# Three attention fronts rebuilt as one pipeline per batch, with stores of 2 KB rows and an earlier first load

### What is the reference?

```python
def _layernorm(x, axis=-1, eps=1e-05):
    m = jnp.mean(x, axis=axis, keepdims=True)
    v = jnp.var(x, axis=axis, keepdims=True)
    return (x - m) / jnp.sqrt(v + eps)
...
qkv = (x @ Wqkv + bqkv).reshape(B, L, 3, n_heads, head_dim)      # a
scores = jnp.einsum('bqhd,bkhd->bhqk', q, k) / math.sqrt(head_dim)
scores = scores + slopes[None, :, None, None] * bias[None, None]
...
scores = jnp.einsum('bhsd,bhtd->bhst', q, k) / jnp.sqrt(...)     # b
scores = scores * decay
...
x_centered = xh - jnp.mean(xh, axis=1, keepdims=True)            # c
corr = jnp.einsum('bthd,bThd->bhtT', x_centered, x_centered)
corr = jax.nn.softmax(corr, axis=-1)
out = jnp.einsum('bhtT,bThd->bthd', corr, xh)
...
x = x + _L0_attn_a_ref(_layernorm(x), ...)
x = x + _L0_ffn_ref(_layernorm(x), ...)
x = x + _L0_attn_b_ref(_layernorm(x), ...)
x = x + _L0_ffn_ref(_layernorm(x), ...)
x = x + _L1_attn_a_ref(_layernorm(x), ...)
x = x + _L1_ffn_ref(_layernorm(x), ...)
x = x + _L1_attn_b_ref(_layernorm(x))                            # c
x = x + _L1_ffn_ref(_layernorm(x), ...)
```

### What does the change do?

Layer norm and projection (a, b: `norm_and_project`) or centring (c: `norm_and_centre`) become one block, which does the steps for one batch of 1024 tokens after the other, with two batches in flight. A unit is now 1024 tokens of q or k, so a store has rows of 2 KB and there are half as many in a and b (24 and 48; c keeps 24). Each part is stored when it is ready, not with the third. The rests overwrite the full values. The loads of the first group (batch 0) are issued after the stores of batch 1 (a, b) or 2 (c) instead of behind all stores. In b the decay tables are made between the first batch's turn and its first part. In c the centring and the shifts' last multiplication move from VectorE to ScalarE and the third parts from VectorE to GpSimd. The weights of a and b are fetched in the same block. The attention itself is the same.

```diff
-def project_qkv(nc, tag, XT, w_qkv, b_qk, b_v, V, parts_dram, ...):
+def norm_and_project(nc, tag, X, w, V, parts_dram, ..., fetch, damp=None, prepare=None):
+    VERS = 1 if damp is None else 2
+    UNITS = 2 * VERS
+    RING = 2 * UNITS
...
+        # TensorE
+            turn(0)
+            pe.wait_ge(weights_in, 1)
+            project(0, 0)
+            project(0, 1)
+            for s in range(BATCH):
+                more = s + 1 < BATCH
+                if more:
+                    turn(s + 1)
+                values(s, 0)
+                if more:
+                    project(s + 1, 0)
+                norms(s)
+                values(s, 1)
+                if more:
+                    project(s + 1, 1)
...
+        # VectorE
+            mean(0)
+            mean(1)
+            normalise_step(0)
+            dve.wait_ge(weights_in, 1)
+            for s in range(BATCH):
+                take(s, 0)
+                take(s, 1)
+                if damp is not None:
+                    if s == 0:
+                        dve.wait_ge(prepared, 1)
+                    damped(s, 0)
+                    damped(s, 1)
+                if s + 1 < BATCH:
+                    normalise_step(s + 1)
+                for i in range(UNITS):
+                    rest_of(s, i)
+                bias_values(s, 0)
+                if s >= 1:
+                    longest(s - 1)
+                if s + 2 < BATCH:
+                    mean(s + 2)
+                bias_values(s, 1)
+            longest(BATCH - 1)
...
+        # ScalarE
+            spread(0)
+            spread(1)
+            keep_turned(0)
+            if prepare:
+                act.wait_ge(weights_in, 1)
+                prepare(act).then_inc(prepared, 1)
+            for s in range(BATCH):
+                first_part(s, 0)
+                first_part(s, 1)
+                square_of(s, 0)
+                square_of(s, 1)
+                for i in range(2, UNITS):
+                    first_part(s, i)
+                if s + 1 < BATCH:
+                    keep_turned(s + 1)
+                for i in range(UNITS):
+                    second_part(s, i)
+                if s + 2 < BATCH:
+                    spread(s + 2)
...
         # SyncE
-            for x in range(SPLITS):
...
-                sp.wait_ge(part3, x + 1)
-                for part in range(3):
...
-            for b in range(RING):
-                sp.wait_ge(stored[b], 16 * 3 * (SPLITS // RING))
-            operands.load(sp, 0, 0)
+            fetch(sp)
+            sp.sem_inc(weights_in, 1)
+            for s in range(BATCH):
+                for part, done in enumerate((part1, part2, part3)):
+                    for i in range(UNITS):
...
+                        sp.wait_ge(done, x + 1)
+                        sp.dma_start(parts_dram[v, which, :, slot * HD:(slot + 1) * HD, s * SEQ:(s + 1) * SEQ],
+                                     parts[:, x % RING, part, :]).then_inc(stored[x % RING], 16)
+                if s == 1:
+                    for b in range(UNITS):
+                        sp.wait_ge(stored[b], 16 * 3)
+                    operands.load(sp, 0, 0)
+            for b in range(RING):
+                sp.wait_ge(stored[b], 16 * 3 * 2)
...
-def centre_and_split(nc, tag, XT, parts_dram, shift_dram, head_of, operands):
+def norm_and_centre(nc, tag, X, XN, parts_dram, shift_dram, head_of, operands, ident):
...
+        # ScalarE
+            spread(0)
+            spread(1)
+            for s in range(BATCH):
+                centre(s)
+                first_part(s)
+                square_of(s)
+                second_part(s)
+                norms(s)
+                if s >= 1:
+                    shifts(s - 1)
+                if s + 2 < BATCH:
+                    spread(s + 2)
+            shifts(BATCH - 1)
...
+        # SyncE
+            for s in range(BATCH):
+                for part, done in enumerate((part1, part2, part3)):
+                    sp.wait_ge(done, s + 1)
...
+                if s >= 1:
+                    store_shift(s - 1)
+                if s == 2:
+                    sp.wait_ge(shift_stored[0], 16)
+                    operands.load(sp, 0, 0)
+            store_shift(BATCH - 1)
```

More of the change, by code:

```diff
@@ L189, with norm_and_project @@
 WIN = 2 * SEQ - P
[L192 to L197, removed]
+def norm_and_project(nc, tag, X, w, V, parts_dram, scale, head_of, ident, safe, wide, operands, fetch,
+                     damp=None, prepare=None):
     VERS = 1 if damp is None else 2
-    SPLITS = UNITS * VERS
-    RING = 4
-    BURSTS = UNITS // 4
+    UNITS = 2 * VERS
+    RING = 2 * UNITS
+    HALF_TILES = TPB // 2
     with ExitStack() as stack:
         kk = Kit(nc, stack)
[L204 to L208, removed]
+        XN = kk.sb(f"{tag}_XN", [P, 2, TPB, D])
+        XT = kk.sb(f"{tag}_XT", [P, 2, SEQ])
+        square = kk.sb(f"{tag}_square", [P, TPB, D])
+        neg_mean = kk.sb(f"{tag}_neg_mean", [P, TILES])
+        var = kk.sb(f"{tag}_var", [P, TILES])
+        std = kk.sb(f"{tag}_std", [P, TILES])
+        rstd = kk.sb(f"{tag}_rstd", [P, TILES])
+        eps = kk.sb(f"{tag}_eps", [P, 1])
+        full = kk.sb(f"{tag}_full", [P, RING, SEQ])
+        parts = kk.sb(f"{tag}_parts", [P, RING, 3, SEQ], BF16)
+        squares = kk.sb(f"{tag}_squares", [P, 2, SEQ])
+        longest2 = kk.sb(f"{tag}_longest2", [P, BATCH])
         longest_row = kk.sb(f"{tag}_longest_row", [P, 1])
@@ L230, in project_qkv, with turn, project, values @@
         block = stack.enter_context(nc.Block())
+        cut = [slice(TPB * s, TPB * (s + 1)) for s in range(BATCH)]
         @block.tensor
         def _(pe):
[L234 to L237, removed]
+            def turn(s):
+                pe.wait_ge(normed, s + 1)
+                if s >= 1:
+                    pe.wait_ge(xt_out, s)
+                for t in range(TPB):
+                    last = pe.transpose(turned_ps[:, t, :], XN[:, s % 2, t, :], ident)
+                last.then_inc(turned, 1)
+            def project(s, which):
+                pe.wait_ge(xt_out, s + 1)
+                if s >= 1:
+                    pe.wait_ge(biased, (s - 1) * UNITS + which + 1)
+                for c in range(SEQ // BANK):
+                    last = pe.matmul(qk_ps[:, which, c * BANK:(c + 1) * BANK], w["qkv"][:, which * D:(which + 1) * D],
+                                     XT[:, s % 2, c * BANK:(c + 1) * BANK], start=True, stop=True)
+                last.then_inc(projected, 1)
+            def values(s, half):
+                if s or half:
+                    pe.wait_ge(v_out, 2 * s + half)
+                for t in range(HALF_TILES):
+                    at = (HALF_TILES * half + t) * P
+                    last = pe.matmul(v_ps[:, t, :], XT[:, s % 2, at:at + P], w["qkv"][:, 2 * D:3 * D],
+                                     start=True, stop=True)
+                last.then_inc(v_done, 1)
+            def norms(s):
+                pe.wait_ge(squared, 2 * s + 2)
+                if s >= 1:
+                    pe.wait_ge(longest_done, s)
@@ L238, in norms @@
                 for j in range(4):
-                    last = pe.matmul(norm2_ps[VW * j:VW * (j + 1), m % 2, :], head_of,
-                                     squares[:, (4 * m + j) % (2 * RING), :], start=True, stop=True)
+                    last = pe.matmul(norm2_ps[VW * j:VW * (j + 1), :], head_of,
+                                     squares[:, j % 2, (j // 2) * BANK:(j // 2 + 1) * BANK], start=True, stop=True)
                 last.then_inc(norm2_done, 1)
[L243 to L261, removed]
+            turn(0)
@@ L265, in _ @@
         @block.vector
         def _(dve):
[L267 to L281, removed]
@@ L283, in rest_of, with mean, normalise_step @@
-            def rest_of(x):
-                b = x % RING
+            link = counter(dve, step_done)
+            link(dve.memset(eps[:], LN_EPS))
+            def mean(s):
+                c = cut[s]
+                link(dve.tensor_reduce(neg_mean[:, c], X[:, c, :], AX, ALU.add))
+                dve.tensor_scalar(neg_mean[:, c], neg_mean[:, c], -1.0 / D, None, ALU.mult).then_inc(mean_ready, 1)
+            def normalise_step(s):
+                dve.wait_ge(std_ready, s + 1)
+                if s >= 2:
+                    dve.wait_ge(turned, s - 1)
+                link(dve.reciprocal(rstd[:, cut[s]], std[:, cut[s]]))
+                for t in range(TPB):
+                    n = TPB * s + t
+                    last = dve.tensor_scalar(XN[:, s % 2, t, :], X[:, n, :], neg_mean[:, n:n + 1], rstd[:, n:n + 1],
+                                             ALU.add, ALU.mult)
+                last.then_inc(normed, 1)
@@ new lines, in take, with damped @@
+            def take(s, which):
+                x = s * UNITS + which
+                if s >= 2:
+                    dve.wait_ge(part3, x - RING + 1)
+                dve.wait_ge(projected, 2 * s + which + 1)
```

(252 more changed lines are left out.)

109 lines of the change are left out of this document (57 added, 52 removed).

### Where does the old version spend its time?

The page is one execution under the profiler, slowest core; times in us unless marked ns, Lnnn a source line. Parts: engine busy times, 40 slices in busy tenths (PEclk is TensorE's granted clock), DMA queues, the critical chain, the costliest instruction groups (busy, mean ns, idle before and its releaser), DMA issues. The chain is left out here.

```text
span 3534.1 us, 54453 instructions
## 1 busy us (share of the span) xinstructions
PE 2941.5 (83%) x18300; PEld 1334.8 (38%) x18300; DVE 2218.7 (63%) x3824; ACT 2357.2 (67%) x3465; POOL 407.5 (12%) x265
## 2 busy tenths in 40 slices
PE   4788888899998468888889999888868654999997
PEld 2221223566665211111256666622236541111116
DVE  6677777677777757777767777767789863000004
ACT  5689887555454679999755544465524446999993
POOL 2000000000000400000000000055634310000002
PEclk9799999899999689999989999989979966999997
DMA  4444441000000544443100000000000004222210
GB/s 110 57 55 56 58 58 20 25 0 0 0 0 5 140 58 54 55 54 53 20 25 0 1 0 0 26 1 1 0 0 1 0 3 100 42 42 42 42 28 27
DMA packets 78736, 111.11 MB, mean 31 GB/s; under 512 B 11808, under 2 KB 42528, under 8 KB 77680
## 3 DMA queue, kind: packets, MB, share of 16 engines
q1 hardware_dynamic: 78544, 108.59, 18.4%
HBM read 80.85 MB, written 27.69 MB: 31 GB/s over the span
## 5 line engine op out<-in xcount | busy, mean ns | idle before, releaser
L1444 ACT ACTIVATE m_mix_hidden<-m_mix_up_ps 128x512 f32<-128x512 f32 x512 | 305.8, 597 | 295.4 <-PE m_mix_up_ps L1388 295.4
L823 ACT ACTIVATE b_direct_probs<-b_direct_s_ps 128x1024 f32<-128x1024 f32 x512 | 473.4, 1092 | 17.7 <-PE b_direct_o_ps L771 10.0
L823 ACT ACTIVATE c_att_probs<-c_att_s_ps 128x1024 f32<-128x1024 f32 x512 | 470.2, 1217 | 10.2 <-PE c_att_s_ps L751 7.3
L1396 PE MATMUL m_mix_down_ps<-m_w,m_mix_hidden 128*128 128x128 f32 x4096 | 474.8, 276 | 0.0
L1396 PEld LDWEIGHTS m_mix_down_ps<-m_w,m_mix_hidden 128*128 128x128 f32 x4096 | 467.2, 192 | 15.3 <-issue 15.3
L1388 PE MATMUL m_mix_up_ps<-m_mix_ZT,m_w 128*128 128x512 f32 x1024 | 471.9, 619 | 0.0
L823 ACT ACTIVATE a_direct_probs<-a_direct_s_ps 128x1024 f32<-128x1024 f32 (+10 forms) x512 | 431.9, 937 | 58.6 <-DVE a_direct_s_ps L852 40.1
L852 DVE SCALAR_TENSOR_TENSOR a_direct_s_ps<-distance,slopes,a_direct_s_ps 128x512 f32<-128x512 f32 (+3 forms) x512 | 355.5, 732 | 142.4 <-PE a_direct_s_ps L751 139.7
L849 DVE TENSOR_TENSOR b_direct_s_ps<-b_direct_s_ps,distance 128x512 f32<-128x512 f32 x512 | 335.7, 695 | 160.4 <-PE b_direct_s_ps L751 158.1
L838 DVE COPY c_out_t<-c_att_o_ps 128x512 f32 x32 | 22.1, 692 | 477.3 <-PE c_att_o_ps L771 477.2
L771 PE MATMUL a_direct_o_ps<-a_direct_probs,v_cols 128*32 128x512 f32 (+12 forms) x2168 | 271.4, 552 | 16.5 <-DVE a_out_t L838 15.2
(11 more groups left out here) (330 smaller groups left out, 3516.2 us busy)
## 6 DMA issues: line engine op xcount, KB each, us to landing
qk_parts<-b_qkv_parts SPq DMA_DIRECT2D x96, 128.0 KB, 2.4
qk_parts<-a_qkv_parts SPq DMA_DIRECT2D x48, 128.0 KB, 2.4
a_k_rows<-qk_parts SPq DMA_DIRECT2D x32, 192.0 KB
a_q_rows<-qk_parts SPq DMA_DIRECT2D x32, 192.0 KB
b_k_rows<-qk_parts SPq DMA_DIRECT2D x32, 192.0 KB
b_q_rows<-qk_parts SPq DMA_DIRECT2D x32, 192.0 KB
qk_parts<-c_split_parts SPq DMA_DIRECT2D x24, 256.0 KB, 3.8
c_k_rows<-qk_parts SPq DMA_DIRECT2D x32, 192.0 KB
```

Source lines behind the costliest of these rows:

```text
L823: act.activation(probs[:, J % 2, j, lo:hi], s_ps[:, slot(hg, n), lo:hi], ACT.Exp).then_inc(exped, 1)
L1396: last = pe.matmul(down_ps[:, t % 2, e, :], hidden[:, e * HALVES + h, t * P:(t + 1) * P], w["w2"][:, e * HALVES + h, :], start=(h == 0), s ...
L1444: act.activation(hidden[:, f, :], up_ps[:, f % UP_BANKS, :], ACT.Silu).then_inc(silu_done, 1)
```

### How fast was the old version?

| what | a | b | c |
|---|---|---|---|
| front's first instruction (VectorE, or the weights' load in b), us | 15.78 | 1134.14 | 2899.85 |
| first store of parts issued | 44.56 | 1167.94 | 2936.80 |
| stores of parts: number, KB each | 48, 128 | 96, 128 | 24, 256 |
| issue of these stores ends | 80.87 | 1236.72 | 2955.52 |
| first load of the first group issued | 82.72 | 1238.60 | 2959.32 |
| last of these loads issued | 88.30 | 1243.16 | 2966.13 |
| next loads issued, in the block of the attention | 102.80 | 1257.08 | 2967.76 |

### Faster or slower?

New time over old: 0.9866, so faster.

The changed kernel took 3482.29 us (median of 4 runs, 3478.46 to 3491.22), against 3530.04 us for the kernel before in the same session: a ratio of 0.9866, 95% interval 0.9849 to 0.9884. The profiled execution, the slowest of the four, took 3491.22 us, with a span of 3489.5 us.

What follows compares the result with a forecast made beforehand. The prediction took the three fronts to stand alone on the path, with VectorE's nearly unbroken work setting a and b; savings of 10, 21 and 12 us sum to 43 us, giving 3487 us, range 3468 to 3506.

Steps and rivals of the forecast that it cites:

- the fronts stand alone on the path: Fronts a, b and c: nothing else runs beside them, so each microsecond they lose is one off the whole.
- the loads leave the path: First group's loads behind each front's last store: moved up, they save 6 us in a, about the same in b, 7 in c.
- the choice behind a and b, some 14 us, stays: Behind fronts a and b: the choice between two forms still costs some 14 us after the change.
- the pipeline over batches keeps VectorE nearly unbroken: Fronts: VectorE works nearly unbroken between about 10 us fill and 12 us tail; a takes 63 us, b 88, c 54.
- the chain of hand-overs: Turn, copy, project, take, parts with two batches in flight: with GpSimd's delays, 5 us more per batch, about 3547 us.
- GpSimd holding VectorE up: Fronts: GpSimd's longer subtractions hold up VectorE; with the hand-overs, each of twelve batches costs 5 us more.
- DMA does not become the limit with 2 KB rows: Store stretches of the fronts: DMA is busy only 0.61 to 0.66, so it should not become the limit.
- The sum: All three fronts: 10 us saved in a, 21 in b and 12 in c, 43 us together.

### Why was the prediction right?

**The main cause.** The gain of 48 us comes for the most part from the moved loads, and in a and b they bring it only where the buffers last while the loads move; the new pipeline has buffers for two batches. With the loads alone put back behind the stores, the changed kernel took 3517.68 us instead of 3482.29: 35 of the 48 us are gone. With nothing but the early loads, the kernel before took as long as ever (ratio 1.0003, 0.9994 to 1.0013), since ScalarE then stood 18.66 us in a and 17.33 in b waiting for a free buffer. With rings of eight units instead of four in the kernel before, the early loads brought 17.8 us (3526.37 to 3508.62), of which some 5 in c, where no ring was changed.

**That the fronts stand alone on the path: right.** From start to first score the three fronts lost 47.5 us, and the whole span 44.6.

**That the loads leave the path: right, but mis-sized.** The prediction took 6, 5 and 7 us for them, 18 in all: the time in which the queue issues them. Put back behind the stores they cost 14.1, 13.4 and 8.5 us, 36 in all. A DMA row on SyncE's queue ends with the issue, not when the data is there: in front a before, the last load's row ended at 88.7 us, and DMA was still busy for 0.51 to 0.96 of the time, in windows of 2 us, until 100 us. The first score, at 103.97 us, waited for that. The Trainium skill says so in "Perfetto Trace Analysis", section "DMA Instruction — HWDGE (DVE, Sync)": the profiler's window of a DMA instruction does not hold the movement of the data. The trace with the loads put back agrees: 5.5 us of issue, and 20 us until the data was used.

**That the choice behind a and b, some 14 us, stays: wrong.** With loads in flight the attention's code began 13.9 us (a) and 12.8 us (b) after the issue of the last load before the change, and 13.8 and 13.2 us with the loads put back. With the loads issued behind the choice, and so nothing in flight, it began 4.0 and 5.5 us after the bound, the value that decides, was ready; in the changed kernel 4.8 and 4.7. So the 14 us were not a fixed cost: most of them went when the loads were moved, and they ran beside the loads' transfer, not behind it.

**That the pipeline over batches keeps VectorE nearly unbroken: wrong for a and c, right for b.** The prediction set VectorE's 46 us (a) and 74 us (b) between a fill and a tail of about 10 and 12 us, 22 in all, but added 17 and 14 without saying why it took less. Its gains of 10, 21 and 12 us left 4, 16 and 5 us beside the loads; with the loads behind the stores, the pipeline measured -4.9 (slower), 15.5 and 0.9 us by the fronts of one trace each, and 12.9 us over the whole kernel (3530.59 to 3517.68). In a the fill, up to the first take (VectorE's copy of the projected q and k out of TensorE's result), took 15.9 us instead of 10; VectorE was busy for 31.5 of the 42.8 us from the first take to the last batch's; and the tail to the last store's issue was 11.7 us. VectorE's takes of the four batches and its waits show what broke its work; the last two rows are of the view of waits (us in total, times, longest), for VectorE and TensorE from 28 to 88 us of the changed kernel:

```profile
31.64 1.28 DVE L330 TENSOR_SCALAR a_qkv_full<-a_qkv_qk_ps,a_b_qk 128x1024 f32<-128x1024 f32 x1 [7.08 <-PE a_qkv_qk_ps L264]
...
46.70 2.47 DVE L330 TENSOR_SCALAR a_qkv_full<-a_qkv_qk_ps,a_b_qk 128x1024 f32<-128x1024 f32 x2
...
60.47 2.47 DVE L330 TENSOR_SCALAR a_qkv_full<-a_qkv_qk_ps,a_b_qk 128x1024 f32<-128x1024 f32 x2
...
74.45 2.47 DVE L330 TENSOR_SCALAR a_qkv_full<-a_qkv_qk_ps,a_b_qk 128x1024 f32<-128x1024 f32 x2
...
DVE a_V L356 <- PE a_qkv_v_ps L273: 13.1, 6, 4.1
...
PE a_qkv_turned_ps L256 <- DVE a_qkv_XN L321: 11.7, 3, 4.3
```

A batch takes 14.3 us ((74.45 - 31.64) / 3), where VectorE's 46 us of work over four batches are 11.5. VectorE waits 13.1 us for the values from TensorE, and TensorE 11.7 us for the normalised tiles from VectorE. Each batch passes through turn, copy, project and take, one engine after the other, and the next batch's take stands behind this batch's last values in VectorE's order. This is the chain of hand-overs that the prediction had named as the way to the other side, at about 3 us for a batch of a instead of 5. No run changed the order, so what each wait costs is read from this trace and not measured apart. The other half of that warning, GpSimd holding VectorE up, was small: two operations of front a beside GpSimd's subtractions took 2.4 us more than elsewhere. In b each batch has twice the parts, so VectorE has enough to do (9 of 10 us and more from 1150 to 1180) and the norm disappears beside the stores: the first store is issued 18.7 us after the start instead of 33.8. In c the stores begin 14.7 us after the start, as counted, instead of 37. But the batches follow 10 to 13 us apart (ScalarE centres them from 2870.44, 2881.68, 2895.05 and 2905.01 us on), and so with the loads behind the stores the last store's issue ended 56.0 us after the start, where it was 55.7 before. What sets that pace in c was not tested.

**That DMA does not become the limit with 2 KB rows: right.** None of the four compute engines waited for a store in the changed fronts a and b. The rows themselves are worth little: with every store of a and b split into rows of 1 KB the kernel took 3489.14 us, 7 us more and not clear of scatter; of the three fronts only b got longer, by 7.5 us.

**The sum.** The prediction's 18 us for the loads and 25 for the pipeline were 35 and 13. One term was 17 us too small and the other 12 too large, so 43 came out near the measured 48. That the time fits so well is luck; its division was wrong. The shares hold in this order, pipeline first and loads after it: taken first, the early loads brought nothing.

### What carries over to other kernels?

Price a load that stands behind a stage by the time until its first reader starts, not by the time the queue takes to issue it. A load moved up into a stream of stores on the same queue can delay the stores behind it (here 11.0 us to land instead of 2.4), so count first whether the buffers of that stream last as long as the load's transfer. When a change has several parts, put each back alone and also do it alone: here neither the early loads (0 us) nor the deeper ring (4 us) did what both did together (22 us).

### What did the hardware show?

Stores issued behind loads on the same queue landed late: with early loads in the old fronts, the stores right behind them took 11.0 us to land in a instead of 2.4, and ScalarE waited 18.7 us for a free buffer in a and 17.3 in b. The Trainium skill, "DMA: Bandwidth & Descriptors", section "Queues, rings and completion order", has each DMA engine take a queue's descriptors in ring order, though a later one may finish its write before an earlier one; the 11.0 us to landing and the wait of 18.66 us agree with the order.

With some 1.6 MB of loads in flight the code behind a choice began 12.8 to 13.9 us after the last load's issue; with nothing in flight it began 4.0 to 5.5 us after the bound. In c, where no choice stands between, the attention's first instruction came 0.9 us after the last load's issue with loads in flight as well. Why the code is late was not tried apart. A hint: of the five packets that the profile of the kernel before counts as instruction between 82 and 102 us, four moved only between 98 and 100 (the code of attention a began at 102.60); with the loads behind the choice such packets moved from 88 to 92 (code at 92.17). That they waited for the loads is a guess. The delay cost nothing of its own, as the first score waited for the loads until about 1 us after it.

A 128x8 operation of VectorE took 2.13 us in the changed kernel where it took 0.17 at the start of the same front, with GpSimd idle. It ran beside the second of two subtractions of GpSimd, which are one row from 55.55 to 59.77 us, and ended with it. The two rows of the timeline:

```profile
55.55 4.22 POOL L455 TENSOR_TENSOR a_qkv_parts<-a_qkv_full,a_qkv_parts 128x1024 bf16<-128x1024 f32 x2 [9.65 <-ACT a_qkv_parts L428]
...
57.67 2.13 DVE L312 TENSOR_SCALAR a_qkv_neg_mean<-a_qkv_neg_mean 128x8 f32<-128x8 f32 x1
```
